# Two FFN products of a token mixer in 16-bit halves, small operands in PSUM, and new instruction orders

### What is the reference?

```
x = x + attn_a(layernorm(x))   # per-head linear recurrence over tokens, RMS norm, product with o_w
x = x + ffn(layernorm(x))
x = x + attn_b(layernorm(x))   # 16 heads; softmax among the 4 sequences at each token
x = x + ffn(layernorm(x))

ffn(x):
    base   = x @ W.T                                  # 256 -> 256
    proj   = l2norm(x @ Wp.T + bp)                    # 256 -> 64
    logits = proj @ l2norm(sim) * exp(min(temp, c))   # 4 experts
    lw     = softmax(logits); only the top expert keeps its weight
    return base + sum_e lw[e] * (x @ Wd_e.T) @ Wu_e.T # ranks 1, 2, 4, 8
```

### Which lines change?

- `rest` and `base` take `XTH`, `XTL` (16-bit halves of the transposed rows) and `WF_HI`, `WF_LO` (halves of 64 times the weights): 24 products of 16 bits each in place of 8 of 32 bits. ScalarE writes the high half, VectorE the low half; `keep_rest` divides by 64.
- `small` is left to VectorE: `SM`, `SI`, the router's maximum and the results of `bn_aggr` (`MV`) move to it. `rest_ps` and `ssq_ps` move into the `tp` banks.
- The sums of squares are a step of their own, after `project`.
- VectorE makes `eq` and the first step of `cu`, GpSimd did; the scales of attn_b are 3 operations of GpSimd, where they were 9; the variance of norms 1 and 3 is finished by GpSimd, not ScalarE.
- All four engines get a new order of their slots, and `QKV_BANK` is new.

```diff
+        WF_HI = sb("WF_HI", [P, ND, D + REST], F16)
+        WF_LO = sb("WF_LO", [P, ND, D + REST], F16)
...
-        rest_ps = small[:, 0:S * REST].rearrange("p (s r) -> p s r", s=S)
-        ssq_ps = small[:, 340:340 + S]
+        rest_ps = tp[:, 1, 0:S * REST].rearrange("p (s r) -> p s r", s=S)
+        ssq_ps = tp[:, 0, 0:S]
+        SM = [small[:, 344 + 32 * h:376 + 32 * h].rearrange("p (i g) -> p i g", i=S) for h in range(2)]
+        SI = [small[:, 408 + 32 * h:440 + 32 * h].rearrange("p (i g) -> p i g", i=S) for h in range(2)]
+        router_max = [small[:, 472 + S * k:472 + S * (k + 1)] for k in range(2)]
+        MV = {k: small[:, 480 + S * k:480 + S * (k + 2)].rearrange("p (s a) -> p s a", s=S) for k in (0, 2)}
...
             def rest(k):
                 for s in range(S):
+                    n = 0
                     for c in range(ND):
-                        mm = pe.matmul(rest_ps[:, s, :], XT[k][:, c, s * P:(s + 1) * P],
-                                       W_FFN[:, c, D:D + REST], start=c == 0, stop=c == ND - 1)
+                        for xT, w in ((XTH, WF_HI), (XTH, WF_LO), (XTL, WF_HI)):
+                            mm = pe.matmul(rest_ps[:, s, :], xT[k][:, c, s * P:(s + 1) * P],
+                                           w[:, c, D:D + REST], start=n == 0, stop=n == 3 * ND - 1)
+                            n += 1
...
             def base(k):
...
-                        mm = pe.matmul(acc[:, s, :], XT[k][:, c, s * P:(s + 1) * P], W_FFN[:, c, 0:D],
-                                       start=s % 2 == 0 and c == 0, stop=False, skip_group_check=True)
+                        for xT, w in ((XTH, WF_HI), (XTH, WF_LO), (XTL, WF_HI)):
+                            mm = pe.matmul(acc[:, s, :], xT[k][:, c, s * P:(s + 1) * P], w[:, c, 0:D],
+                                           start=s % 2 == 0 and n == 0, stop=False, skip_group_check=True)
+                            n += 1
...
-            def keep_T(k):
+            def high_T(k):
                 for c in range(ND):
-                    a = act.activation(XT[k][:, c, :], tp[:, c, :], ACT.Copy)
-                a.then_inc(xT_ready[k], 1)
+                    a = act.activation(XTH[k][:, c, :], tp[:, c, :], ACT.Copy)
+                a.then_inc(xT_high[k], 1)
...
+            def low_T(k):
+                dve.tensor_tensor(XTL[k][:, :, :], tp[:, :, :], XTH[k][:, :, :], ALU.subtract
+                                  ).then_inc(xT_ready[k], 1)
...
-                link(dve.tensor_reduce(G[k]["m"][:, :], G[k]["lg"][:, :, :], AX.X, ALU.max))
-                dve.tensor_tensor(G[k]["d"][:, :, :], G[k]["lg"][:, :, :],
-                                  G[k]["m"][:, :, None].broadcast_to([P, S, NE]), ALU.subtract
-                                  ).then_inc(d_ready[k], 1)
+                link(dve.tensor_reduce(router_max[k], G[k]["lg"][:, :, :], AX.X, ALU.max))
+                top = router_max[k][:, :, None]
+                dve.tensor_tensor(G[k]["eq"][:, :, :], G[k]["lg"][:, :, :], top.broadcast_to([P, S, NE]), ALU.is_ge)
+                dve.tensor_tensor(G[k]["cu"][:, :, 1:NE], G[k]["lg"][:, :, 0:NE - 1],
+                                  top.broadcast_to([P, S, NE - 1]), ALU.is_lt)
+                dve.tensor_tensor(G[k]["d"][:, :, :], G[k]["lg"][:, :, :], top.broadcast_to([P, S, NE]),
+                                  ALU.subtract).then_inc(d_ready[k], 1)
```

More of the change, by code:

```diff
@@ L90, in token_mixer_stack @@
         Y = sb("Y", [P, ND, S, P])
-        XT0 = sb("XT0", [P, ND, S * P])
+        XTH = [sb(f"XTH{k}", [P, ND, S * P], F16) for k in range(2)]
+        XTL = [sb(f"XTL{k}", [P, ND, S * P], F16) for k in range(2)]
         FFN1 = sb("FFN1", [P, 2, S * D])
         XN3 = FFN1[:, 0, :].rearrange("p (s d) -> p s d", s=S)
-        XT = [XT0[:, :, :], FFN1[:, 1, :].rearrange("p (c n) -> p c n", c=ND)]
         XLT = sb("XLT", [P, ND, S, P])
@@ L190, in token_mixer_stack @@
         x1_ready = sem("x1_ready")
+        xT_high = [sem(f"xT_high{k}") for k in range(2)]
         xT_ready = [sem(f"xT_ready{k}") for k in range(2)]
@@ L351, in gains @@
                 pe.wait_ge(qk_multiplied, 1)
-                pe.matmul(small[:, 0:ND], head_ones, qk_prod[:, :], start=True, stop=True
+                pe.matmul(acc[:, 0, 0:ND], head_ones, qk_prod[:, :], start=True, stop=True
                           ).then_inc(gain_summed, 1)
@@ L358, in sim_sums @@
                 pe.wait_ge(sim_squared, 1)
-                pe.matmul(small[0:PROJ, 8:8 + NE], ones[0:PROJ, 0:PROJ], SIM2[:, :], start=True,
+                pe.matmul(acc[0:PROJ, 0, 8:8 + NE], ones[0:PROJ, 0:PROJ], SIM2[:, :], start=True,
                           stop=True).then_inc(sim_summed, 1)
@@ L404, in transposes, with sum_squares @@
                 mm.then_inc(done, 1)
+            def sum_squares():
+                for s in range(S):
+                    mm = pe.matmul(ssq_ps[:, s:s + 1], YSQ[:, 0, s * P:(s + 1) * P], ones[:, 0:1],
+                                   start=True, stop=True)
+                mm.then_inc(squares_totalled, 1)
             def project():
-                for s in range(S):
-                    pe.matmul(ssq_ps[:, s:s + 1], YSQ[:, 0, s * P:(s + 1) * P], ones[:, 0:1],
-                              start=True, stop=True)
                 for s in range(S):
@@ L481, in slot @@
                 if on[1]:
-                    wait(qkv_kept[12], 1)
-                    qkv_group(par, 14)
+                    wait(qkv_kept[9], 1)
+                    qkv_group(par, 15)
                 if on[2]:
@@ L487, in slot @@
                 if on[1]:
-                    wait(qkv_kept[9], 1)
-                    qkv_group(par, 15)
+                    wait(qkv_kept[7], 1)
+                    qkv_group(par, 14)
                 if on[3]:
@@ L499, in slot @@
                 if on[1]:
-                    qkv_group(par, 13)
+                    wait(qkv_kept[8], 1)
+                    qkv_group(par, 10)
                 if on[0]:
@@ L513, in slot @@
                     wait(scanned, 3)
+                    wait(oT_kept[1], 0, 3)
                     ends(tp1_users, 2)
@@ L517, in slot @@
                     transposes(XN, ln_T[2])
+                if on[0]:
+                    wait(oT_kept[1], 0, 3)
+                    out_project(3)
                 if on[1]:
-                    wait(qkv_kept[14], 1)
-                    qkv_group(par, 17)
                     wait(qkv_kept[15], 1)
+                    qkv_group(par, 13)
                     qkv_group(par, 16)
@@ L570, in slot @@
                     base(1)
[L571 to L574, removed]
                 if on[2]:
-                    qkv_group((par + 1) % 2, 10)
+                    wait(xl_ready, 2)
+                    wait(qkv_kept[17], 1)
+                    qkv_group((par + 1) % 2, 4)
+                    wait(qkv_kept[0], 2)
+                    qkv_group((par + 1) % 2, 3)
                 if on[0]:
@@ L580, in slot @@
                     gate_T(1)
-                if on[2]:
-                    wait(qkv_kept[4], 2)
-                    qkv_group((par + 1) % 2, 11)
                 if on[1]:
+                    wait(oT_kept[0], 1, 1)
+                    o_transposes(0, 3)
                     wait(pv_added[1], 1, 0)
                     wait(hgT_kept[1], 0)
-                    ends(tp0_users, 6)
+                    ends(tp0_users, 7)
                     o_transposes(1, 0)
                 if on[2]:
[L590 to L597, removed]
+                    wait(qkv_kept[2], 2)
+                    qkv_group((par + 1) % 2, 11)
                 if on[0]:
@@ L601, in slot @@
                 if on[2]:
+                    wait(qkv_kept[4], 2)
+                    qkv_group((par + 1) % 2, 6)
+                if on[3]:
+                    if t == -2:
+                        router_weights()
+                    wait(ln_rows[1], 3)
+                    wait(oT_kept[1], 1, 0)
+                    transposes(XN, ln_T[1])
+                if on[2]:
+                    wait(qkv_kept[3], 2)
+                    qkv_group((par + 1) % 2, 12)
                     wait(qkv_kept[11], 2)
-                    qkv_group((par + 1) % 2, 6)
+                    qkv_group((par + 1) % 2, 5)
+                    wait(ffn_added[1], 0)
+                    value_of_key_0()
                 if on[3]:
@@ L606, in slot @@
                     rest(0)
+                if on[2]:
+                    wait(qkv_kept[6], 2)
+                    qkv_group((par + 1) % 2, 8)
                 if on[1]:
                     wait(pv_added[1], 1, 1)
-                    ends(tp1_users, 7)
+                    wait(rest_kept[0], 3)
+                    ends(tp1_users, 9)
                     o_transposes(1, 1)
+                if on[2]:
+                    wait(qkv_kept[12], 2)
+                    qkv_group((par + 1) % 2, 9)
+                if on[1]:
+                    wait(pv_added[1], 1, 2)
+                    ends(tp0_users, 9)
```

(225 more changed lines are left out.)

311 lines of the change are left out of this document (71 added, 240 removed).

### What did one profiled run look like?

The page is one execution under the profiler, slowest core; times in us unless marked ns, Lnnn a source line. Parts: engine busy times, 40 slices in busy tenths (PEclk is TensorE's granted clock), DMA queues, the critical chain, the costliest instruction groups (busy, mean ns, idle before and its releaser), DMA issues.

```text
span 1178.6 us, 18938 instructions
## 1 busy us (share of the span) xinstructions
PE 1068.9 (91%) x6762; PEld 779.0 (66%) x6762; DVE 948.8 (81%) x1553; ACT 578.9 (49%) x1449; POOL 908.7 (77%) x1131
## 2 busy tenths in 40 slices
PE   2549799999999999999999999999999999999974
PEld 2435467776776767776776767776776767766663
DVE  3247899898989899898979898898979798797721
ACT  1335354636364654636364654636373755544312
POOL 1244878889788878889788878789787978788662
PEclk9769899999999999999999999999999999999986
DMA  6000000100000000100000000100000000000000
GB/s 244 1 0 19 1 18 2 36 1 19 19 18 18 18 18 0 36 0 18 18 18 18 18 18 0 36 0 18 18 18 19 18 19 2 18 1 20 1 18 18
DMA packets 20024, 23.51 MB, mean 20 GB/s; under 512 B 1693, under 2 KB 18698, under 8 KB 19850
## 3 DMA queue, kind: packets, MB, share of 16 engines
q1 hardware_dynamic: 19978, 22.91, 5.9%
HBM read 14.52 MB, written 8.39 MB: 19 GB/s over the span
## 4 chain that ended last, share of the span: by engine, by line
DVE 37%; PE 31%; POOL 12%; issue 12%; ACT 7%; DMA 0%; SPq 0%; DVEq 0%; POOLq 0%; ACTq 0%
PE qkv_ps L393 9%; DVE QK L1294 7%; PE acc L459 6%; DVE SC L1301 6%; DVE OT_LO L1278 4%; PE acc L413 4%; POOL PV L949 4%; DVE Y L1225 4%; DVE BS L1203 3%; PE small L421 3%; PE tp L402 3%; DVE SD L1310 3%; POOL XL L987 2%; DVE NM L1208 2%; PE tp L451 2%
## 5 line engine op out<-in xcount | busy, mean ns | idle before, releaser
L949 POOL TENSOR_TENSOR PV<-V,PR 128x1536 f32<-128x1536 f32 x128 | 352.7, 2761 | 11.8 <-DVE PR L1318 11.8
L1294 DVE TENSOR_TENSOR QK<-K,qkv_ps 128x1536 f32<-128x1536 f32 x128 | 222.4, 1748 | 4.6 <-PE qkv_ps L393 1.8
L1301 DVE TENSOR_REDUCE SC<-QK 128x24 f32<-128x1536 f32 x128 | 221.5, 1741 | 0.7
L710 ACT ACTIVATE OT_HI<-tp 128x512 f16<-128x512 f32 x128 | 75.1, 587 | 232.2 <-PE tp L451 232.2
L957 POOL TENSOR_TENSOR PV<-PV 128x512 f32<-128x512 f32 x128 | 162.8, 1273 | 5.0
L393 PE MATMUL qkv_ps<-W_HI,DHI 128*128 128x512 f16 x384 | 146.2, 381 | 1.1 <-DVE QK L1294 0.8
L393 PE MATMUL qkv_ps<-W_HI,DLO 128*128 128x512 f16 x384 | 146.1, 381 | 0.0
L393 PE MATMUL qkv_ps<-W_LO,DHI 128*128 128x512 f16 x384 | 146.1, 380 | 0.0
L459 PE MATMUL acc<-W_OUT_HI,OT_HI 128*128 128x256 f16 x512 | 140.4, 274 | 2.5 <-DVE OT_LO L1278 2.4
L451 PE MATMUL tp<-identity,PV 128*128 128x128 f32 x1024 | 135.3, 276 | 7.5 <-DVE carry L1229 3.5
L459 PE MATMUL acc<-W_OUT_LO,OT_HI 128*128 128x256 f16 x512 | 140.2, 274 | 0.0
(11 more groups left out here) (152 smaller groups left out, 2256.6 us busy)
## 6 DMA issues: line engine op xcount, KB each, us to landing
X<-in_x SPq DMA_DIRECT2D x16, 512.0 KB, 3.9
out_x<-X SPq DMA_DIRECT2D x16, 512.0 KB, 2.9
PV<-in_w_qkvT SPq DMA_DIRECT2D x3, 1024.0 KB, 10.7
FFN<-in_w_v SPq DMA_DIRECT2D x1, 1024.0 KB, 4.8
V<-in_w_outT SPq DMA_DIRECT2D x1, 768.0 KB, 6.6
W_FFN<-in_w_ffnT SPq DMA_DIRECT2D x1, 335.0 KB, 3.5
WO_A<-in_o_wT SPq DMA_DIRECT2D x1, 256.0 KB, 2.8
V<-in_w_outT SPq DMA_DIRECT2D x1, 256.0 KB, 6.7
```

The costliest lines, as they stand in the source:

```text
L710: act.activation(OT_HI[:, S * h:S * h + S, i * P:(i + 1) * P], tp[:, (S * h + i) % 2, :].rearrange("p (q n) -> p q n", q=NF // 2), ACT.Cop ...
L949: pool.tensor_tensor(PV[:, i, :, :].rearrange("p j (g d) -> p j g d", g=HH), V[h][:, :, :].rearrange("p j (g d) -> p j g d", g=HH), PR[h][ ...
L1294: dve.tensor_tensor(QK[i % 2][:, :, :], K[h][:, :, :], qkv_ps[QKV_BANK[g]][:, None, :].broadcast_to([P, NKEY, FH]), ALU.mult).then_inc(qkv ...
L1301: summed[i % 2] = mark(dve.tensor_reduce(SC[h][:, i, 1:4, :], QK[i % 2][:, :, :].rearrange("p j (g d) -> p j g d", g=HH), AX.X, ALU.add))
```

### What were the times without the change?

| | before |
|---|---|
| median of 3 runs | 1182.16 us (1182.02 to 1182.46) |
| profiled execution, its time / its span | 1180.43 us / 1178.6 us |
| TensorE busy | 1068.9 us, 91% |
| VectorE busy | 948.8 us, 81% |
| GpSimd busy | 908.7 us, 77% |
| ScalarE busy | 578.9 us, 49% |
| chain that ended last | VectorE 37%, TensorE 31%, GpSimd 12%, issue 12%, ScalarE 7% |
| SD (128 x 128 subtraction), mean from 200 to 1000 us | 1553 ns |
| d (128 x 16 subtraction), mean from 200 to 1000 us | 596 ns |

### Faster or slower?

Run time went down by 2.9%.

The changed kernel takes 1147.88 us, the median of 4 runs (1146.67 to 1149.12), where the kernel before takes 1182.17 us: the ratio is 0.971, with a 95% interval of 0.9693 to 0.9727. The profiled execution took 1149.12 us, its span is 1147.3 us.

The account below looks back on a forecast made before the run. The prediction took TensorE to bound the kernel: 2.4 us saved a block over fourteen blocks gives 34 us, and about 5 us more from less idle time, so 1143 us, range 1122 to 1164.

Parts of the forecast that it names:

- The 2.4 us saved a block on TensorE: FFN base and router products in 16-bit halves: 0.8 and 0.4 us saved, each twice a block; 38 us over sixteen blocks.
- The `base` product: FFN base product on TensorE: 3.62 us in 32 bits, about 2.8 us as 24 16-bit products, 0.8 us saved.
- the router's product: Router product on TensorE: 1.91 us in 32 bits, about 1.5 us as 24 narrow 16-bit products, 0.4 us saved.
- VectorE and GpSimd end 1 to 3 us a block below before: VectorE gains subtractions but loses slow small operations, GpSimd's chains shorten; both keep up with a block of 63.5 us.
- freed latency and the new order: May give back some of TensorE's 1.5 us of idle time a block, about 5 us more in all.
- The way to a slower kernel: Router sums and sums of squares in transposes' PSUM banks make TensorE wait: 3 us a block, about 1190 us; slower 0.06.
- Fourteen of the sixteen blocks: TensorE does not fill the first and last 100 us, so the saving counts for fourteen blocks: 34 us.

### Why was the prediction right, and which terms were off?

The prediction was 1143 us in a range of 1122 to 1164, and faster with a chance of 0.92; the kernel took 1147.9 us, where the one before takes 1182.2. Its direction and its cause hold. Four of its steps do not, and that the time came within 5 us is in part luck: the halves saved 0.9 us a block more than was said, and the jumps back of the loop, which had no term, cost 17.5 us.

The main cause: TensorE set the pace, and 16-bit halves shortened its work. With only the two FFN products put back to 32 bits the changed kernel took 1197.7 us instead of 1147.9, and a block 65.9 us instead of 62.6. But this holds only together with the rest of the change. The halves alone in the kernel before made it slower, 1208.6 us against 1180.9 us of the kernel before run beside it: about half of that is TensorE waiting for VectorE, the rest the jump back of the loop, which costs that kernel too. And the rest without the halves made it slower as well, 1197.7 us against 1182.4, where a block without a jump takes as long as before and the four jumps cost 19 us.

Point by point:

- The 2.4 us saved a block on TensorE were too few. The halves saved 3.3 us a block. The `base` product was sized rightly (0.8 us forecast, 0.83 measured from its start to the next work: 3.46 us before, 2.63 after). The mis-sized term is the router's product, 0.4 us forecast and 0.83 measured (1.75 and 0.92 us): its 83-column products start 0.04 us apart, and the forecast took the 0.06 us of 128-column ones.
- That VectorE and GpSimd end 1 to 3 us a block below before and keep up with TensorE holds: their busy times fell by 2.2 and 2.7 us a block, and `NM`, an operation on 4 elements, fell from 2128 to 162 ns. But this was not a side matter. With the small operands put back into SBUF the kernel took 1174.2 us, so 26 of the 34 us depend on them. The prediction called them off the path and gave them no price.
- That freed latency and the new order give back part of TensorE's 1.5 us of idle time a block, 5 us in all, is a step that failed outright. Idle time of TensorE grew by 20 us, by two new waits. The new order puts the copy of the scan's carry, 8 elements in SBUF, beside GpSimd's product of 2.76 us: it takes 2.7 us where it took 0.17, and TensorE waits 1.44 us a block for it. With the carry in PSUM the kernel took 1116.9 us, 31 us less. And at the jump back of the loop TensorE waits 2.7 to 3.3 us, four times, and behind three of these waits it works some 3 us at half clock: with the loop written out the kernel took 1133.6 us, 14 us less.
- The way to a slower kernel was that the router sums and sums of squares share PSUM banks with the transposes and each hand-over becomes a wait. These two did not cost much: TensorE's waits for the low halves come to 4.9 us in the whole execution. But the wait for the carry's copy is itself a hand-over of those banks, from the scan to the transposes, so the kind of wait came, at half of the 3 us a block and from another user of the banks.
- Fourteen of the sixteen blocks were counted in full, none at the ends. The twelve blocks between the fourth and the sixteenth copy of the carry gave 23.5 us (3.4 us each, less 17.5 us at the four jumps), the start gave 8, the end nothing; together the 31.3 us by which the span is shorter. The start gave more than that count has, and the jumps took a good part away.

### What carries over to other kernels?

When an engine sets the pace and another is 90% busy, price both together: work taken from the first comes back only if the second is relieved in the same step, and each half of such a change can be slower alone. After any new order, look for short VectorE operations that last as long as a GpSimd operation beside them, and give one operand of them a place in PSUM. When the program of a loop changes, look at the first instruction behind the jump, and at whether the instruction queue still moves packets while the loop runs.

### What did the runs show of the hardware?

- A VectorE copy of 128 x 8 elements from SBUF to SBUF took 2.67 us beside a GpSimd product of 2.76 us that reads and writes SBUF, and 0.17 us beside the same product with its output in PSUM. Subtractions of two SBUF operands were slow as well: in the same order of work, 128 x 128 took 892 ns on average, and 287 ns with one operand in PSUM.
- Products of 83 columns in 16 bits start 0.04 us apart, those of 256 columns 0.11 us apart; 24 of them take 0.92 and 2.63 us, where 8 products in 32 bits took 1.75 and 3.46 us.
- The jump of a loop cost 2.7 to 3.3 us of waiting and, three times of four, about 3 us at half of TensorE's clock, 3.3 to 5.0 us of a block's time in all; the kernel before had none of it. Between 400 and 800 us, inside the loop, the kernel before fetched no instruction packet and the changed one 28. A kernel with as many TensorE products as the one before showed the cost in two waits of up to 2.0 us at each jump. With the loop written out the kernel fetched 57 packets in all, and TensorE waited for none.
